# Value products in three terms of 64 columns, scaled on VectorE as they leave PSUM

### Which function is being tuned?

```python
nkv = _rmsnorm(x @ w_ckv, kv_norm_w)                 # 64 latent columns per token
scores = jnp.einsum('bhqd,bhkd->bhqk', q, k) * attn_scale
scores = jnp.where(causal[None, None], scores, -jnp.inf)
probs = jax.nn.softmax(scores, axis=-1)
out = jnp.einsum('bhqk,bhkd->bhqd', probs, v)        # v = nkv @ w_dv
out = out.transpose(0, 2, 1, 3).reshape(b, s, h * d_v)
return out @ w_proj
```

### What was edited?

The value products write one 64-column PSUM region per tile of queries, in three matmuls a block: upper part times upper latents, upper part times lower latents, lower part times upper latents. VectorE multiplies that region by the inverse row sums straight into `o`. GpSimd makes the inverse row sums with a power of minus one. `row_sum` has three buffers instead of two, and ScalarE waits for the inversion of three heads earlier before it overwrites one.

```diff
-            def keep_output(h):
-                pool.wait_ge(o_summed, h + 1)
-                pool.wait_ge(r_sum_done, h + 1)
-                nc.gpsimd.tensor_tensor(o[:, :, h * RKV:(h + 1) * RKV], o_raw[:, h % 2, :, :],
-                                        r_sum[:, h % PT, :].unsqueeze(2).to_broadcast([P, NOWN, RKV]), ALU.mult
-                                        ).then_inc(o_kept, 1)
+            def invert_sums(h):
+                for e in exp_done:
+                    pool.wait_ge(e, h + 1)
+                if h >= PT:
+                    pool.wait_ge(o_kept, h - PT + 1)
+                nc.gpsimd.tensor_tensor(r_sum[:, h % PT, :], row_sum[:, h % PT, :], minus_one[:, :], ALU.pow
+                                        ).then_inc(r_sum_done, 1)
...
-                if h >= 5:
-                    keep_output(h - 5)
+                if h >= 3:
+                    invert_sums(h - 3)
...
-            def invert_sums(h):
...
-                nc.vector.reciprocal(r_sum[:, h % PT, :], row_sum[:, h % 2, :]).then_inc(r_sum_done, 1)
-
-            def sum_output(h):
+            def keep_output(h):
                 dve.wait_ge(pv_done, NOWN * (h + 1))
-                if h >= 2:
-                    dve.wait_ge(o_kept, h - 1)
-                nc.vector.tensor_reduce(o_raw[:, h % 2, :, :], o_b[:, 0:NOWN * 2 * RKV].rearrange(
-                    "p (t s n) -> p t n s", t=NOWN, n=RKV), AX_X, ALU.add).then_inc(o_summed, 1)
+                dve.wait_ge(r_sum_done, h + 1)
+                nc.vector.tensor_tensor(o[:, :, h * RKV:(h + 1) * RKV],
+                                        o_b[:, 0:NOWN * RKV].rearrange("p (t n) -> p t n", t=NOWN),
+                                        r_sum[:, h % PT, :].unsqueeze(2).to_broadcast([P, NOWN, RKV]), ALU.mult
+                                        ).then_inc(o_kept, 1)
...
             def exps(h, i):
                 act.wait_ge(max_done[i], h + 1)
+                if h >= PT:
+                    act.wait_ge(r_sum_done, h - PT + 1)
...
             def values(h, i):
                 if h >= 1:
-                    pe.wait_ge(o_summed, h)
+                    pe.wait_ge(o_kept, h)
...
-                dst = o_b[:, i * 2 * RKV:(i + 1) * 2 * RKV]
+                dst = o_b[:, i * RKV:(i + 1) * RKV]
...
-                    for n, (pr, w) in enumerate(((p_hi, 2 * RKV), (p_lo, RKV))):
-                        mm = nc.tensor.matmul(dst[:, 0:w], pr[:, h % PT, first_block[i] + k, :], v16[:, k, 0:w],
-                                              start=(k == 0 and n == 0), stop=(k == last and n == 1))
+                    for n, (pr, v) in enumerate(((p_hi, 0), (p_hi, RKV), (p_lo, 0))):
+                        mm = nc.tensor.matmul(dst, pr[:, h % PT, first_block[i] + k, :], v16[:, k, v:v + RKV],
+                                              start=(k == 0 and n == 0), stop=(k == last and n == 2))
```

More of the change, by code:

```diff
@@ L1145, in latent_attention_and_ffn @@
         v16 = sb("v16", [P, TPB, 2 * RKV], F16)
-        o_raw = sb("o_raw", [P, 2, NOWN, RKV])
         kq = sb("kq", [P, 2 * S + 4 * QN], F32R)
@@ L1158, in latent_attention_and_ffn @@
         neg_max = sb("neg_max", [P, 2, NOWN])
-        row_sum = sb("row_sum", [P, 2, NOWN])
         PT = 3
+        row_sum = sb("row_sum", [P, PT, NOWN])
         r_sum = sb("r_sum", [P, PT, NOWN])
@@ L1190, in latent_attention_and_ffn @@
         hi_turned, lo_turned = ([sem(f"{n}{i}_turned") for i in range(2)] for n in ("hi", "lo"))
-        pv_done, r_sum_done, o_summed, o_kept = (sem(n) for n in ("pv_done", "r_sum_done", "o_summed", "o_kept"))
+        pv_done, r_sum_done, o_kept = (sem(n) for n in ("pv_done", "r_sum_done", "o_kept"))
         ot_done, ot_hi_done, ot_lo_done, y_done, x_added = (sem(n) for n in (
@@ L1218, in latent_attention_and_ffn @@
         first_block = (FIRST, 0)
+        minus_one, minus_one_set = sb("minus_one", [P, NOWN]), sem("minus_one_set")
         LAST = H - 1
@@ L1283, in split_query @@
                                         ).then_inc(q_lo_done, 1)
-            def keep_output(h):
-                pool.wait_ge(o_summed, h + 1)
-                pool.wait_ge(r_sum_done, h + 1)
-                nc.gpsimd.tensor_tensor(o[:, :, h * RKV:(h + 1) * RKV], o_raw[:, h % 2, :, :],
-                                        r_sum[:, h % PT, :].unsqueeze(2).to_broadcast([P, NOWN, RKV]), ALU.mult
-                                        ).then_inc(o_kept, 1)
+            def invert_sums(h):
[5 more added lines that the diff above has]
+                                        ).then_inc(r_sum_done, 1)
+            nc.gpsimd.memset(minus_one[:, :], -1.0).then_inc(minus_one_set, 1)
+            pool.wait_ge(minus_one_set, 1)
             inverse_deviation(L, pool, norm, [OWN[1]], 1, 1)
@@ L1307, in _ @@
                 split_query(h)
-                if h >= 5:
-                    keep_output(h - 5)
-            for h in range(H - 5, H):
-                keep_output(h)
+                if h >= 3:
+                    invert_sums(h - 3)
+            for h in range(H - 3, H):
+                invert_sums(h)
             for n in range(NOWN):
@@ L1387, in probs_rows_lo @@
                                         ).then_inc(rows_lo_done, 1)
-            def invert_sums(h):
[L1390 to L1393, removed]
-                nc.vector.reciprocal(r_sum[:, h % PT, :], row_sum[:, h % 2, :]).then_inc(r_sum_done, 1)
-            def sum_output(h):
-                dve.wait_ge(pv_done, NOWN * (h + 1))
-                if h >= 2:
-                    dve.wait_ge(o_kept, h - 1)
-                nc.vector.tensor_reduce(o_raw[:, h % 2, :, :], o_b[:, 0:NOWN * 2 * RKV].rearrange(
-                    "p (t s n) -> p t n s", t=NOWN, n=RKV), AX_X, ALU.add).then_inc(o_summed, 1)
+            def keep_output(h):
+                dve.wait_ge(pv_done, NOWN * (h + 1))
+                dve.wait_ge(r_sum_done, h + 1)
[3 more added lines that the diff above has]
+                                        ).then_inc(o_kept, 1)
             for tiles in ([OWN[1]], rest):
@@ L1437, in _ @@
                 if h >= 3:
-                    sum_output(h - 3)
+                    keep_output(h - 3)
                 masked_half(h, 0)
                 probs_lo(h - 1, GROUPS - 1)
-                invert_sums(h - 1)
-            sum_output(H - 3)
+            keep_output(H - 3)
             for g in on_pe(LAST):
                 probs_lo(LAST, g)
-            invert_sums(LAST)
             for n in range(NOWN):
-                sum_output(H - NOWN + n)
+                keep_output(H - NOWN + n)
                 dve.wait_ge(ot_hi_done, n + 1)
@@ L1529, in exps @@
                 nc.scalar.activation(dst, src, ACT.Exp,
-                                     scale=-1.0, bias=neg_max[:, h % 2, i:i + 1], accum_out=row_sum[:, h % 2, i:i + 1]
+                                     scale=-1.0, bias=neg_max[:, h % 2, i:i + 1], accum_out=row_sum[:, h % PT, i:i + 1]
                                      ).then_inc(exp_done[i], 1)
```

### Where does the old version spend its time?

How to read it: one execution, slowest core, us unless ns; L and a number is a source line. 1 busy time by engine, 2 the same in 40 slices (tenths; PEclk the granted TensorE clock), 3 DMA queues, 4 the chain that set the end, 5 groups by cost and what they waited for, 6 DMA issues and landing times.

```text
span 227.4 us, 4519 instructions; the slowest of 8 cores (225.0 to 227.4 us)
## 1 busy us (share of the span) xinstructions
PE 211.7 (93%) x1595; PEld 181.8 (80%) x1595; DVE 158.2 (70%) x409; ACT 129.0 (57%) x270; POOL 86.9 (38%) x156
## 2 busy tenths in 40 slices
PE   6799999798999999999999979999999999699994
PEld 6489888596889889787787756888888887599893
DVE  3547222896577356667699679999999999854453
ACT  2444766536334323334574389898898897733351
POOL 4236797462020001701475536556656532112000
PEclk9999999999999999999999999999999999999999
DMA  5987982003994000000000026869586598900001
GB/s 134 276 240 171 198 204 40 3 3 73 241 286 141 0 3 0 1 0 1 3 0 3 0 48 138 101 134 118 129 124 142 111 114 151 97 3 0 0 3 46
DMA packets 54775, 19.78 MB, mean 87 GB/s; under 512 B 44384, under 2 KB 54752, under 8 KB 54752
## 3 DMA queue, kind: packets, MB, share of 16 engines
q1 hardware_dynamic: 54752, 19.49, 42.1%
HBM read 11.36 MB, written 0.26 MB: 51 GB/s over the span
## 4 chain that ended last, share of the span: by engine, by line
DVE 23%; PE 19%; issue 6%; DMA 2%; POOL 1%; SPq 1%; ACT 1%; DVEq 0%; POOLq 0%
DVE wide L1385 7%; DVE pair L1369 4%; DVE b_half_min L1360 4%; PE pair L1096 4%; DVE b_p_lo L1377 3%; PE pair L1758 2%; PE pair L1615 2%; PE one L759 2%; PE one L1105 2%; DMA b_p_lo<-wide 2%; DVE b_o_raw L1400 2%; DVE b_neg_max L1369 2%; PE pair L1664 1%; PE one L1698 1%; PE pair L772 1%
## 5 line engine op out<-in xcount | busy, mean ns | idle before, releaser
L1664 PE MATMUL pair<-b_kq 128*128 128x512 f32 x144 | 41.0, 409 | 2.7 <-DVE wide L1385 2.3
L1664 PEld LDWEIGHTS pair<-b_kq 128*128 128x128 f32 x144 | 24.6, 188 | 7.2 <-issue 1.5
L165 POOL TENSOR_TENSOR ln_var_eps<-ln_mv,eps 128x1 f32<-128x1 f32 (+3 forms) x13 | 2.7, 209 | 61.8 <-DVE ln_mv L158 61.6
L1698 PEld LDWEIGHTS one<-b_v,b_p_hi 128*128 128x128 f16 x192 | 16.4, 98 | 6.1 <-issue 5.0
L1529 ACT ACTIVATE pair<-pair,b_neg_max 128x1024 f32<-128x1024 f32 x15 | 16.4, 1090 | 7.5 <-DVE b_neg_max L1369 7.5
L1698 PE MATMUL one<-b_v,b_p_hi 128*128 128x128 f16 x192 | 18.6, 221 | 2.0 <-DMA b_p_lo<-wide 1.4
L1385 DVE TENSOR_TENSOR wide<-pair,wide 128x1024 f16<-128x1024 f32 x15 | 18.3, 1220 | 0.0
L1698 PE MATMUL one<-b_v,b_p_lo 128*128 128x64 f16 x192 | 18.0, 193 | 0.0
L967 PE MATMUL pair<-f_xt_hi,gu_hi 128*128 128x512 f32 x44 | 17.6, 400 | 0.3 <-ACT f_xt_hi L923 0.3
L930 ACT ACTIVATE f_gate<-pair,gate_s 128x512 f32<-128x512 f32 (+1 forms) x12 | 8.3, 689 | 16.8 <-PE pair L967 16.8
L967 PE MATMUL pair<-f_xt_hi,gu_lo 128*128 128x512 f32 x44 | 17.4, 396 | 0.0
(11 more groups left out here) (221 smaller groups left out, 630.2 us busy)
## 6 DMA issues: line engine op xcount, KB each, us to landing
wide<-in_w_proj SPq DMA_DIRECT2D x1, 2048.0 KB, 15.4
wide<-in_w_dq_nope_t SPq DMA_DIRECT2D x1, 1536.0 KB, 9.3
x_res<-in_x SPq DMA_DIRECT2D x3, 256.0 KB, 6.6
wide<-in_gate_t SPq DMA_DIRECT2D x2, 320.0 KB, 6.2
wide<-in_up_t SPq DMA_DIRECT2D x2, 320.0 KB, 3.8
wide<-in_down_t SPq DMA_DIRECT2D x1, 640.0 KB, 5.3
w_dk<-in_w_dk_nope_t SPq DMA_DIRECT2D x1, 512.0 KB, 7.9
w_dv<-in_w_dv_t SPq DMA_DIRECT2D x1, 512.0 KB, 9.2
```

The source lines that it names most:

```text
L1664: mm = nc.tensor.matmul(s_b[i][h % 2][:, a, :], q[:, h % 2, own], keys[:, a * CH:(a + 1) * CH], start=(n == 0), stop=(n == len(terms) - 1))
L1698: mm = nc.tensor.matmul(dst[:, 0:w], pr[:, h % PT, first_block[i] + k, :], v16[:, k, 0:w], start=(k == 0 and n == 0), stop=(k == last and ...
```

### How long did it take before?

| | |
|---|---|
| median of 3 runs | 229.59 us (228.45 to 230.34) |
| profiled execution, its time / span of the slowest core | 229.09 / 227.4 us |
| busy share PE / DVE / ACT / POOL | 93% / 70% / 57% / 38% |
| granted TensorE clock, slowest core | 0.998 |
| chain that ended last, by engine | DVE 23%, PE 19%, issue 6% |
| starts of line 1385 in that chain, heads 1 to 5 | 134.38, 138.46, 142.53, 146.77, 151.01 us |
| idle of PE before score products (line 1664, 144) | 2.7 us |
| idle of PE before value products of the upper part (line 1698, 192) | 2.0 us |
| value products of a head, first start to the transposes behind them | 1.03 us (174.91 to 175.94) |
| idle of GpSimd before line 1280 (14), released by ScalarE | 24.0 us |

### Did it help?

Change in run time: -0.92%.

The changed kernel took 227.61 us (median of 6 runs) against 229.62 us. The ratio is 0.9908, 95% interval 0.988 to 0.9936: faster by 0.9%, some 2.1 us. The ratio leaves out one run of 250.83 us, in which the cores of one die had a granted clock of 0.82 to 0.84. The forecast was 229.6 us, no change.

What follows compares the result with a forecast made beforehand. The prediction took TensorE to set the pitch after the change: twelve heads times 0.00 to 0.03 us, less 0.2 us for first heads and end, about zero, so 229.6 us, range 227.2 to 233.8.

Steps and rivals of the forecast that it cites:

- VectorE gets lighter by 0.20 us a head: VectorE in the latent attention: scaling instead of summing saves 0.12 us, dropping the reciprocal 0.08; alone, twelve heads return 2.4 us.
- TensorE becomes the limit, so most of that turns into waiting: Attention heads: TensorE does not get lighter and sets the pitch, so VectorE's saving of 0.20 us becomes waiting for scores.
- TensorE's pitch is 4.21 to 4.28 us: Attention heads after the change: TensorE's estimated time per head, priced at 0.00 to 0.03 us lost over twelve heads.
- Three products of 64 columns take 0.09 us a block: Value products on TensorE: 0.09 us a block against 0.086, so 12 blocks add about 0.03 to 0.06 us a head.
- a pace of 0.043 us a product is the danger: Strongest opposing case, value products: 36 take 1.54 us instead of 1.03; with half the 0.5 us hidden, 232.8 us.
- GpSimd's part is off the path: GpSimd swaps a multiply for a power, has 24.0 us of idle time, and nothing there is on the path.
- About 0.2 us for the first heads and the end: First heads, where no values run, and the end of the attention: a gain of 0.2 us in the sum.

### Why was the prediction wrong?

The kernel got 0.9% faster where no change was forecast. The main cause: VectorE set the pace of the 16 attention heads before the change, at 4.239 us a head, and the change took it below what TensorE needs, 4.18 to 4.19 us. From head 1 to head 15, each taken at the start of the VectorE operation that frees the scores' PSUM, that returned 0.8 us. With the lower latents left out of 10 of the 12 blocks, which spares TensorE some 0.3 us a head, the kernel before kept its pitch at 4.238 us, while the changed kernel fell to 4.044 us. Both sides of the claim are shown.

- *VectorE gets lighter by 0.20 us a head.* Right: its own need fell from 4.238 us to 4.044 us, by 0.19. The parts were off a little: the reciprocal counted 0.06 instead of 0.08, and scaling in place of summing 0.13 instead of 0.12.
- *TensorE becomes the limit, so most of that turns into waiting.* Right as a mechanism. Of 0.19 us a head, 0.05 arrived.
- *TensorE's pitch is 4.21 to 4.28 us.* This is the step that failed. It measured 4.18 to 4.19 us. The sum priced it as a loss of 0.00 to 0.03 us a head against 4.24, though the stated 4.21 to 4.28 reaches from a gain of 0.03 to a loss of 0.04; the heads gained 0.05. The forecast took TensorE as busy all the time, because the scores started only 0.16 us after VectorE freed their PSUM and hardly any idle was shown. But that short distance was the wait itself: with TensorE unloaded it was 0.14 us, and with VectorE lighter it grew to 0.57 us. Six score products and the gap behind them took 1.47 us before (173.44 to 174.91) and 1.38 us after (173.85 to 175.23); the 0.09 us was waiting, booked as work. Value products gave 0.03 us of it back.
- *Three products of 64 columns take 0.09 us a block; a pace of 0.043 us a product is the danger.* The price of the products was right: 36 took 1.06 us, 29.4 ns each, at a granted clock of 1.00, the 2.4 GHz level. The danger did not come; its own sum is 0.1 us off (half of 0.51 us over twelve heads is 3.1, so 232.7 us and not 232.8). The Trainium skill, "TensorE: Matmul & The Clock Gate", section "Wait — 56ns, not 53.3ns?", puts back-to-back matmuls at that level at their columns by 2.4 GHz plus about 2.5 ns, which makes an estimate of 29.2 ns for 64 columns. The trace agrees with its 29.4 ns.
- *GpSimd's part is off the path.* Right: 0.70 us per inversion, against 0.15 us on VectorE, and the time didn't suffer.
- *About 0.2 us for the first heads and the end.* This term was too small. The first heads gave 0.12 us, and two stretches behind the heads gave 0.3 us each in the traces.

First, an accident of addresses: the change adds an 8-byte tensor, which moves the buffers of the last feed-forward block by 32 bytes to multiples of 64. That block took 12.0 us instead of 12.3. With only such a tensor added to the kernel before, the block took 12.0 us on five cores and 12.2 on three; with the tensor tucked away in another one, the changed kernel's block took 12.3 us again. The times are too coarse for it: the kernel before with the tensor took 228.4 us against 228.77 (ratio 0.9979, interval 0.9953 to 1.0005), and the changed kernel took 227.53 us without the shift and 227.61 with it. So 0.3 us of the measured gain has nothing to do with the idea of the change.

Second, the stretch from head 15 to the transposes of `o`, where TensorE waits for the last DMA transposes (1.4 us on the slowest core, both before and after): 6.23 us on average before, 5.93 after, 5.42 in the changed kernel without the shift. Single cores of the kernel before ranged from 5.9 to 6.8 us, and from 5.3 to 7.6 us with the lower latents left out; no run isolated the cause.

The heads (0.8 us), the block (0.3) and this stretch (0.3) make 1.4 of the 2.1 us. The interval of the ratio is about 0.6 us either way, and in 19 and 23 later runs the kernel before had medians of 229.01 and 228.77 us rather than 229.62. Against those the 227.61 us are 1.2 to 1.4 us less, but the changed kernel was not run beside them. So the rest is most likely chance, which is not shown.

Which part of the change did it? Moving the reciprocal alone to GpSimd, with products and sum as before, took 226.77 us against 229.01 (ratio 0.9906, the shift included): as much as the whole change. Its pitch is 4.178 us, with VectorE's operations still back to back, and that is already what the changed kernel reaches. The other part alone, the three products and the scaling from PSUM with the reciprocal left on VectorE, has a pitch of 4.174 us as well, but its first heads stay at 4.07 us and its last round took 4.53 us instead of 4.12 to 4.14, and in time it hardly gained (ratio 0.9982, interval 0.995 to 1.0014). Each part alone brings VectorE down to TensorE's pitch or below, so the other one adds nothing to it.

### What carries over to other kernels?

When two engines look packed, look at the distance between a release and the start it releases: the same short distance in every round (here 0.14 to 0.18 us) can be a wait, even if the profile prints no idle time and the engine's group just reads a little longer. To size what is won behind the old limit, take the second engine's own need from rounds in which it isn't held back, and subtract such waits. Here the first heads with value products had it: the distance shrank from 0.33 to 0.16 us over four heads, by up to 0.08 us a head, which was TensorE's slack. And when a change adds or drops a buffer, compare stretches that it doesn't touch: here a shift of 32 bytes passes for 0.3 us of the 2.1 us gained.

### What was not expected of the hardware?

- The same float32r matmuls of 256 columns ran at 0.118 us apiece with their moving operand's buffer 32 bytes past a multiple of 64 bytes, and at 0.113 us at a multiple of 64. Which of the four moved buffers matters (the inputs, the gate or the hidden values) was not separated. In one run three of eight cores showed only a third of it, and in another one core did.
- The step between pairs of a weight load and a float16 matmul of 64 columns is 29.4 ns, 36 in a row, each with its own load of 128 x 128 weights, whose record lasts 0.10 us. Here a product of 128 columns and one of 64, each with its weight load, took 86 ns together, so the loads were hidden. The Trainium skill, "TensorE: Matmul & The Clock Gate", section "Back-to-back issue gap", has about 81 ns per matmul for streams of such pairs at 128 columns. The trace differs from it, as a pair of 128 columns and one of 64 took 86 ns together, and the measurement decides.
- A reciprocal of 128 x 2 elements took 0.15 us on VectorE but cost it only 0.06 us a head (4.239 us with it, 4.178 without).
